# Recurrence and shared tiles of a two-layer AdaLN and mixture-of-experts block in another order, with the high halves of the rows written by ScalarE

### What is the reference?

```python
# layer 0: x = x + ffn0(cond0(x))    (quantised feed-forward network)
# layer 1: x = x + moe(recurrence(x, cond)), with 2 batches of 1024 tokens, D = 256
def recurrence(s, init):                        # W_f, W_i, W_h: 256 x 256
    f = sigmoid(s @ W_f.T + b_f); i = sigmoid(s @ W_i.T + b_i)
    g = f + i + EPS
    new = i / g * (s @ W_h.T + b_h)
    log_ret = log(f / g + EPS); L = cumsum(log_ret, axis=1)
    scaling = exp(L[:, -1:] - padded(L)[:, :-1])   # sums from the end
    return cumsum(scaling * new, axis=1) + exp(L) * init[:, None]

def moe(x):                                     # 8 experts, I = 938, top 2
    out = swiglu(x, shared_gate_up, shared_down)
    probs = softmax(x @ gate_weight.T); top_p, sel = top_k(probs, 2)
    for e in range(8):
        out = out + weight(e) * swiglu(x, gate_up[e], down[e])
    return out
```

### Which lines change?

Batch 1's gate sums and logarithms move from shared tiles 0 and 1 ahead of the tiles, its scans from tiles 2 and 3 to 0 and 1, and the rest one tile earlier or as the tables say. Instead of multiplying by exp(-log g), computed by ScalarE, GpSimd subtracts log g from the backward sums before their exponential is taken. The weight units of the shared expert stand elsewhere between the gates. The first logits move into tile 0, the rows of tiles 4 to 7 into tile 1. A row's high half is written by ScalarE with the row's scale, its low half by VectorE, in the tile loop one tile later than the scale. The maxima of experts 0 and 1 move to tiles 10 to 12 and are spread over the partitions by TensorE, not by GpSimd; their split units go to tiles 13 to 16. The sends go out in two batches of 16 at tiles 9 and 10. The first five routed tiles are written out ahead of the loop on ScalarE and VectorE. The diff, cut:

```diff
-BESIDE = {6: [(0, 0), (0, 1)], 8: [(0, 2)], 10: [(0, 3)], 11: [(1, 0), (1, 1)], 12: [(0, 4)], 13: [(1, 2)],
-          14: [(1, 3)], 15: [(1, 4)]}
...
+MAXIMA = {10: ((0, 0, 1), (0, 0, 0), (0, 1, 1)), 11: ((0, 1, 0), (1, 0, 1), (1, 1, 1)), 12: ((1, 0, 0), (1, 1, 0))}
+OWN = {11: 0, 12: 1}
+HIGH_AT = {13: (((0, 0), (0, 1)), (), ((0, 2), (0, 3))), 14: (((0, 4),), ((0, 5),), ((0, 6), (0, 7))),
+           15: ((), ((1, 0), (1, 1)), ((1, 2), (1, 3))), 16: (((1, 4),), ((1, 5),), ((1, 6), (1, 7)))}
+LOW_AT = {13: ((), ((0, 0),), ((0, 1), (0, 2))), 14: (((0, 3),), ((0, 4),), ((0, 5), (0, 6))),
+          15: (((0, 7),), ((1, 0),), ((1, 1), (1, 2))), 16: (((1, 3),), ((1, 4),), ((1, 5), (1, 6), (1, 7)))}
...
-SENDS = {9 + n: range(8 * n, 8 * n + 8) for n in range(4)}
-SUMS = {0: (4, 5), 1: (6, 7)}
-LOGS, EXPS = 1, 3
-SCANS = (2, 3)
-TERMS = (4, 5)
-TURN = (6, 7)
-EARLY_LOW = (3,)
-LOGITS, CHOOSE, WEIGH, PLACE = 6, 7, 8, 9
-LOGITS_AT = ((2, 0), (6, D))
+SENDS = {9: range(0, T), 10: range(T, TOPK * T)}
+SCANS = (0, 1)
+ROWS = {1: 4, 5: 8, 7: 12}
+EXPS = 2
+TERMS = (3, 4)
+TURN = (5, 7)
+LOGITS, CHOOSE, WEIGH, PLACE = 5, 6, 8, 9
+LOGITS_AT = (6, D)
...
-            def times_inverse(batch, c):
+            def less_sum(batch, c):
                 m = batch * DC + c
                 t = slice(batch * SEQ, (batch + 1) * SEQ)
-                pool.wait_ge(scaled, HALVES * (m + 1))
-                pool.wait_ge(inv_ready, m + 1)
-                G.tensor_tensor(cand[:, c, t], cand[:, c, t], igate[:, c, t], ALU.mult).then_inc(info_ready, 1)
-            for batch in range(BATCH):
-                for c in range(DC):
-                    m = batch * DC + c
-                    for n in (HALVES * m + 1, HALVES * m + 2):
-                        b, _ = rec_at(n - 1)
-                        t = slice(b * BLK, (b + 1) * BLK)
-                        pool.wait_ge(gates_done, n)
-                        G.tensor_tensor(cand[:, c, t], cand[:, c, t], igate[:, c, t], ALU.mult).then_inc(scaled, 1)
-                    if batch == 0:
-                        times_inverse(batch, c)
+                pool.wait_ge(logs_run, 2 * m + 2)
+                G.tensor_tensor(fgate[:, c, t], fgate[:, c, t], gsum_whole(batch, c), ALU.subtract)\
+                    .then_inc(info_ready, 1)
+            def times_gate(n):
+                b, c = rec_at(n)
+                t = slice(b * BLK, (b + 1) * BLK)
+                pool.wait_ge(gates_done, n + 1)
+                G.tensor_tensor(cand[:, c, t], cand[:, c, t], igate[:, c, t], ALU.mult).then_inc(scaled, 1)
+            for n in range(DC * HALVES):
+                times_gate(n)
+            for c in range(DC):
+                less_sum(0, c)
+            for n in range(DC * HALVES, NB * DC):
+                times_gate(n)
...
-                if k in (2, 3):
-                    times_inverse(1, k - 2)
+                if k in SCANS:
+                    less_sum(1, SCANS.index(k))
                 if k >= 2:
                     pool.wait_ge(meta_ready, k - 1)
                     add(k - 2, (k - 2) % RING)
-                for e, step in BESIDE.get(k, ()):
-                    if step == 1:
-                        full_max(e + 1)
...
-            def inverse(batch, c):
-                t = slice(batch * SEQ, (batch + 1) * SEQ)
-                m = batch * DC + c + 1
-                act.wait_ge(logs_ready, m)
-                act.wait_ge(scaled, HALVES * m)
-                A(igate[:, c, t], gsum_whole(batch, c), ACT.Exp, scale=-1.0).then_inc(inv_ready, 1)
...
-            for n in range(2):
-                gates(n)
-                drain_x1r(n)
-            weight_high(SHARED_SLOT, 0, (0,))
-            logs(0, 0)
+            def high_rows(t0, n, scaled_by):
+                act.wait_ge(rows_scaled, scaled_by)
+                for t in range(t0, t0 + n):
+                    halves = rows[:, t, 0:D].bitcast(F16)
+                    A(halves[:, 0:D], hrow[:, t % 4, :], ACT.Copy, scale=rstat[:, 2, t - t0:t - t0 + 1])\
+                        .then_inc(rows_high, 1)
+            gates(0)
+            drain_x1r(0)
+            weight_high(SHARED_SLOT, 0, (0, 1))
+            gates(1)
+            drain_x1r(1)
+            weight_high(SHARED_SLOT, 0, (2, 3))
             gates(2)
             drain_x1r(2)
-            weight_high(SHARED_SLOT, 0, (1,))
-            inverse(0, 0)
+            weight_high(SHARED_SLOT, 0, (4, 5, 6))
             gates(3)
             drain_x1r(3)
-            logs(0, 1)
+            for c in range(DC):
+                logs(0, c)
             exps(0, 0)
-            inverse(0, 1)
-            weight_high(SHARED_SLOT, 0, (2,))
+            weight_high(SHARED_SLOT, 0, (7,))
             gates(4)
             drain_x1r(4)
-            weight_high(SHARED_SLOT, 0, (3,))
             exps(0, 1)
-            weight_high(SHARED_SLOT, 0, (4, 5))
             for n in (5, 6):
                 gates(n)
                 drain_x1r(n)
-            weight_high(SHARED_SLOT, 0, (6, 7))
             drain_rows(0)
+            high_rows(0, 2, 1)
             gates(7)
             drain_x1r(7)
-            drain_rows(4)
+            high_rows(2, 2, 2)
+            for c in range(DC):
+                logs(1, c)
...
+            def high_at(k, place):
+                for e, n in HIGH_AT.get(k, ((), (), ()))[place]:
+                    weight_high(e, e + 1, (n,))
...
+                high_at(k, 0)
+                if k - 1 in ROWS:
+                    high_rows(ROWS[k - 1], 4, 3 + list(ROWS).index(k - 1))
                 sum_h(k)
-                for e, step in BESIDE.get(k, ()):
-                    high_step(e, step, 1)
+                high_at(k, 1)
...
-                for e, step in BESIDE.get(k, ()):
-                    high_step(e, step, 2)
-                if k == LOGS:
-                    for c in range(DC):
-                        logs(1, c)
-                    for c in range(DC):
-                        inverse(1, c)
...
             def own_maximum(v):
-                dve.wait_ge(max_step, v * 2 + 2)
+                dve.wait_ge(max_step, v * 4 + 4)
                 V.tensor_reduce(own_max[:], part_max[:], AX.X, ALU.max).then_inc(wmax_part, 1)
+            def reduce_max(v):
+                dve.wait_ge(max_turned, v)
+                V.tensor_reduce(all_max[0:2, 0:1], max_rows, AX.X, ALU.max).then_inc(max_kept, 1)
...
-            def make_rows(t0):
-                dve.wait_ge(rows_raw, t0 + 4)
-                then(V.tensor_reduce(rstat[:, 0, :], hrow, AX.X, ALU.max, apply_absolute_value=True))
-                then(V.tensor_scalar(rstat[:, 1, :], rstat[:, 0, :], TINY, 1.0 / TOP, ALU.max, ALU.mult))
-                then(V.reciprocal(rstat[:, 2, :], rstat[:, 1, :]))
...
+            def scale_rows(t0, n=4):
+                dve.wait_ge(rows_raw, t0 + n)
+                raw_rows = hrow[:, t0 % 4:t0 % 4 + n, :]
+                then(V.tensor_reduce(rstat[:, 0, 0:n], raw_rows, AX.X, ALU.max, apply_absolute_value=True))
+                then(V.tensor_scalar(rstat[:, 1, 0:n], rstat[:, 0, 0:n], TINY, 1.0 / TOP, ALU.max, ALU.mult))
+                V.reciprocal(rstat[:, 2, 0:n], rstat[:, 1, 0:n]).then_inc(rows_scaled, 1)
...
+            def low_rows(t0, n=4):
+                raw_rows = hrow[:, t0 % 4:t0 % 4 + n, :]
+                r = rows[:, t0:t0 + n, :]
+                for q in range(n):
+                    dve.wait_ge(rows_high, t0 + q + 1)
                     halves = r[:, q, 0:D].bitcast(F16)
-                    ins = V.tensor_scalar(halves[:, 0:D], hrow[:, q, :], rstat[:, 2, q:q + 1], None, ALU.mult)
-                then(ins)
-                for q in range(4):
-                    halves = r[:, q, 0:D].bitcast(F16)
-                    V.scalar_tensor_tensor(halves[:, D:2 * D], hrow[:, q, :], rstat[:, 2, q:q + 1], halves[:, 0:D],
-                                           ALU.mult, ALU.subtract).then_inc(rows_ready, 1)
+                    V.scalar_tensor_tensor(halves[:, D:2 * D], raw_rows[:, q, :], rstat[:, 2, q:q + 1],
+                                           halves[:, 0:D], ALU.mult, ALU.subtract).then_inc(rows_ready, 1)
...
             add_gates(0)
             weight_scales(0)
+            low_halves(SHARED_SLOT, 0, (0,))
             add_gates(1)
-            low_halves(SHARED_SLOT, 0, (0,))
-            run_logs(0, 0)
+            low_halves(SHARED_SLOT, 0, (1, 2, 3))
             add_gates(2)
-            run_logs_back(0, 0)
-            low_halves(SHARED_SLOT, 0, (1,))
+            low_halves(SHARED_SLOT, 0, (4, 5, 6))
             add_gates(3)
-            run_logs(0, 1)
-            run_logs_back(0, 1)
-            low_halves(SHARED_SLOT, 0, (2,))
+            for c in range(DC):
+                run_logs(0, c)
+                run_logs_back(0, c)
             sum_terms(0, 0)
-            low_halves(SHARED_SLOT, 0, (3, 4))
+            low_halves(SHARED_SLOT, 0, (7,))
             sum_terms(0, 1)
-            low_halves(SHARED_SLOT, 0, (5, 6, 7))
```

(197 more changed lines are left out.)

14 lines of the change are left out of this document (2 added, 12 removed).

### Where does the old version spend its time?

One profiled execution on the slowest core, in us unless ns is written; L12 is line 12 of the kernel. 1 busy time (PEld: TensorE's weight loads), 2 busy tenths in 40 slices (PEclk: granted clock), 3 DMA queues, 4 the chain that ended last, 5 costly groups with the idle time before them and its releaser, 6 DMA issues.

```text
span 702.9 us, 12620 instructions
## 1 busy us (share of the span) xinstructions
PE 619.5 (88%) x3728; PEld 386.2 (55%) x3729; DVE 469.1 (67%) x982; ACT 479.0 (68%) x690; POOL 187.9 (27%) x206
## 2 busy tenths in 40 slices
PE   5696989668958899879589999999999999999994
PEld 2342434245435476546356666666666666666663
DVE  2898986793637796786356785767768676743331
ACT  2698937992587636677456978778787886866661
POOL 2060001420015201177722232222222222222222
PEclk9898999866879889999979999999999999999998
DMA  8970013010001163122376626211211212121112
GB/s 290 371 281 0 1 61 139 30 46 16 0 1 16 14 235 121 16 83 90 93 254 193 201 32 199 36 30 30 36 31 30 30 30 37 30 30 23 17 16 22
DMA packets 25872, 56.48 MB, mean 80 GB/s; under 512 B 3024, under 2 KB 22096, under 8 KB 24432
## 3 DMA queue, kind: packets, MB, share of 16 engines
q1 hardware_dynamic: 16320, 44.47, 18.0%
q0 software_dynamic: 9520, 11.61, 10.8%
HBM read 37.18 MB, written 18.89 MB: 80 GB/s over the span
## 4 chain that ended last, share of the span: by engine, by line
PE 62%; DVE 14%; ACT 9%; issue 7%; POOL 5%; DMA 2%; POOLq 0%; SPq 0%; ACTq 0%; DVEq 0%
PE ps L1406 28%; PE ps L1429 15%; PE ps L1440 5%; POOL moved_rows L574 5%; PE ps L1324 4%; PE ps L1359 3%; PE ps L1298 2%; PE ps L1375 2%; DVE weight_slots L940 2%; DVE weight_slots L1032 1%; DVE work L1173 1%; PE ps L1397 1%; DVE weight_slots L936 1%; DVE h_T L1196 1%; DVE weight_slots L933 1%
## 5 line engine op out<-in xcount | busy, mean ns | idle before, releaser
L1406 PE MATMUL ps<-weight_slots,xT 128*128 (+1 forms) x1320 | 281.3, 370 | 15.6 <-ACT xT L736 14.3
L1406 PEld LDWEIGHTS ps<-weight_slots,xT 128*128 128x128 f16 x1320 | 130.6, 99 | 147.7 <-ACT xT L736 13.8
L549 POOL DMA_INDIRECT out_rows<-yb,idx x55 | 87.1, 1584 | 309.3 <-ACT yb L732 241.6
L1429 PE MATMUL ps<-weight_slots,h_T 128*128 (+1 forms) x1155 | 140.3, 278 | 10.6 <-DVE h_T L1199 10.6
L1429 PEld LDWEIGHTS ps<-weight_slots,h_T 128*128 128x128 f16 x1155 | 112.2, 99 | 27.2 <-DVE h_T L1199 6.2
L1173 DVE TENSOR_TENSOR work<-work,ps 128x938 f32<-128x938 f32 x55 | 62.2, 1131 | 85.2 <-PE ps L1406 60.6
L1196 DVE TENSOR_TENSOR h_T<-ps,h_T 128x896 f16<-128x896 f32 x55 | 59.9, 1089 | 52.2 <-ACT h_T L740 52.0
L727 ACT ACTIVATE work<-work 128x938 f32<-128x938 f32 x55 | 54.1, 984 | 41.9 <-DVE work L1173 41.9
L736 ACT ACTIVATE xT<-ps 128x512 f16<-128x512 f16 x55 | 32.8, 597 | 67.3 <-PE ps L1397 67.0
L676 ACT ACTIVATE weight_slots<-weight_slots,wscale (+1 forms) x72 | 64.3, 893 | 4.9 <-DVE weight_slots L959 3.9
L959 DVE SCALAR_TENSOR_TENSOR weight_slots<-weight_slots,wscale (+2 forms) x63 | 65.3, 1038 | 3.0 <-ACT weight_slots L676 0.6
(11 more groups left out here) (197 smaller groups left out, 686.1 us busy)
## 6 DMA issues: line engine op xcount, KB each, us to landing
weight_slots<-in_experts SPq DMA_DIRECT2D x9, 2900.0 KB, 10.9
moved_rows<-weight_slots SPq DMA_DIRECT2D x1, 5070.0 KB, 31.4
xin<-moved_rows SPq DMA_DIRECT2D x39, 130.0 KB, 2.1
weight_slots<-in_x_t SPq DMA_DIRECT2D x4, 512.0 KB, 6.9
out_rows<-work SPq DMA_DIRECT2D x16, 128.0 KB, 1.8
weight_slots<-in_w_in_t SPq DMA_DIRECT2D x1, 1024.0 KB, 11.3
weight_slots<-in_w_out SPq DMA_DIRECT2D x1, 1024.0 KB, 11.6
out_rows<-yb,idx POOLq DMA_INDIRECT x55, 3.8
```

The lines of the kernel that those rows point to most:

```text
L549: G.indirect_dma_start(out, bass.IndirectOffsetOnAxis(ap=idx[:, u:u + 1], axis=0), yb[:, u, :], None, compute_op=ALU.add).then_inc(added, 16)
L1406: ins = M(bank(2 * which + b, 0, HALF), xT[:, part, c, :], Wh[:, bass.ds(at + (a + low * I + b * HALF), HALF)], start=(c == 0 and part == ...
L1429: M(bank(6, 0, D), h_T[:, part, c, :], Wh[:, bass.ds(at + (a + low * DU), D)], start=(c == 0 and part == 0 and low == 0), stop=False)
```

### How long did it take before?

| | |
|---|---|
| median of 3 runs | 707.47 us (707.45 to 707.67) |
| profiled execution, its own time | 704.69 us |
| span of the profile | 702.9 us |
| TensorE busy, instructions | 619.5 us (88%), 3728 |
| VectorE busy | 469.1 us (67%) |
| ScalarE busy | 479.0 us (68%) |
| GpSimd busy | 187.9 us (27%) |
| one maximum of a weight part (VectorE, 36 of them) | mean 1.66 us |
| one high half of a weight unit (ScalarE, 72) | mean 0.89 us |
| one low half of a weight unit (VectorE, 63) | mean 1.04 us |
| mean granted clock of TensorE | 0.937 |

### What happened to the run time?

Slower: a run takes 1.2% more time than it did.

The changed kernel takes 716.71 us, median of 4 runs (709.99 to 717.93), against 707.46 us for the kernel before on the same chip: ratio 1.0122, 95% interval 1.0093 to 1.015, so 1.2% slower. The profiled execution took 715.82 us, its span is 714.0 us against 702.9, 11.1 us more. One of the four executions took 709.99 us; it left no trace, and why it was 6 us shorter than the others stays open.

The account below looks back on a forecast made before the run. TensorE was taken to set the pace from the first routed tile, whose start waits for GpSimd's row sends. Sends about 6.5 us shorter and 4 us earlier made about 10.5 us: 697 us, range 688 to 705.

Parts of the forecast that it names:

- from the first routed tile to the end TensorE sets the pace: Routed tiles: a gate and up product begins every 8.31 us, and nothing in the change shortens that.
- the sends take 6.5 us less: GpSimd's 32 row sends, 51.3 us: with two batches, two stores and the maximum leave the chain, about 6.5 us less.
- the sends start 4 us earlier: Ahead of GpSimd's row sends: logarithms, inverses and gate sums leave the tiles, less what returns; net 4 us earlier sends.
- TensorE has finished the shared tiles when the rows land: Before the first routed tile: condition for the 10.5 us gain; TensorE had finished with 11 us to spare.
- The strongest way to the other side: Tiles 10 to 16: crowded maxima, late stores and split units end shared tiles 14 us later, about 711 us; slower 0.10.

### Why was the prediction wrong?

The main cause of the 1.2% loss is the maximum over partitions for the weights of expert 2. By the change it became GpSimd's first all-reduce after the recurrence's elementwise work, and it came behind the queued stores of finished tiles. In the kernel before, GpSimd's first such all-reduce was that of expert 0, at shared tile 6, where nothing waited for the result at once: VectorE took it up at 279.65 us, 6.8 us after it was there, without having idled for it. GpSimd's timeline there, the store ahead of it and the all-reduce, which ran 10.6 us after VectorE had its part ready:

```profile
252.38 1.57 POOL L549 DMA_INDIRECT out_rows<-yb,idx  x1 [6.96 <-ACT yb L732]
272.31 0.55 POOL L515 PARTITION_ALL_REDUCE all_max<-own_max  x1 [18.36 <-issue]
```

and that of expert 2 came without a gap behind the store of tile 15:

```profile
382.38 1.55 POOL L549 DMA_INDIRECT out_rows<-yb,idx  x1 [2.83 <-DMA out_rows<-yb,idx]
383.42 0.88 POOL L515 PARTITION_ALL_REDUCE all_max<-own_max  x1
```

The change gave experts 0 and 1 to TensorE, so these early all-reduces went away, and expert 2's ran at 396.37 us instead of 383.42, after 6.26 us of idling and behind a store that was itself 6.2 us late. VectorE waited 10.16 us for it, TensorE 7.12 us for what VectorE and ScalarE owed it behind that, and of the 12.25 us by which tile 20 comes late, 10.24 us arise between tiles 16 and 20. With nothing but an unused all-reduce put early, where GpSimd had idled, the idling ahead of expert 2's was gone, tile 20 began 7.0 us earlier, and the kernel took 711.25 us (ratio 1.0082 to the kernel before). With this early all-reduce and the maxima of experts 0 and 1 turned later by TensorE it took 710.06 us (ratio 1.0067), and with expert 2's all-reduce put two stores ahead as well, 699.09 us (ratio 0.9908). So moving that one instruction ahead of two stores, in every pass of the loop, is worth 1.6%.

A second cause lies hidden behind the first: TensorE's waits for the maxima of experts 0 and 1, which bring it late to tile 16. Turning these maxima later, alone, left the kernel at 716.18 us, as TensorE then waited longer for expert 2; the time so won counts only once expert 2's all-reduce comes early.

Point by point:

- That from the first routed tile to the end TensorE sets the pace, and that the change touches nothing there: this was the step that failed, a stretch put at no change that lost 10.24 us. TensorE did set the pace in the trace before, but the prediction took this to be safe. GpSimd's queue holds, in order, the sends, the stores and the all-reduces of later experts, so an edit to the sends and to the early maxima reaches the tiles behind them. The prediction took two stores and a maximum out of the chain of the sends and did not ask where the stores would stand instead, nor which all-reduce would now be the first.
- That the sends take 6.5 us less: right, 43.27 us instead of 51.33, 8.06 us less.
- That the sends start 4 us earlier: wrong, they start 0.4 us later. Tile 0 begins 1.2 us later, since ScalarE drains its rows only behind the logarithms of batch 1 (TensorE waits 9.14 us there, 1.61 us before), and the tiles up to the choice of experts win back no more than that.
- That TensorE has finished the shared tiles when the rows land, as it had before with 11 us to spare: wrong, and the second step that failed. The waits for the maxima of experts 0 and 1 are 14.3 us, and each product after them is slower, 7.26 and 6.98 us instead of 4.97, together 18.6 us. TensorE reaches tile 16's rows at 358.8 us, 4.0 us later than before, where they had been expected 10.5 us earlier.
- The strongest way to the other side, as the prediction saw it, was these maxima and late stores holding buffers, with 711 us from shared tiles that end late. The direction was that of the result, the place was not: with the maxima turned later tile 16 began 7.75 us earlier than in the changed kernel, and the kernel still took 716.18 us (ratio 1.0148), as the wait for expert 2 grew to 12.87 us. Stores were late, but what they held up was the all-reduce behind them: between 300 and 408 us ScalarE waited at most 0.43 us ahead of its writes to the stores' buffers (3.18 us, once, with the maxima turned later).
- That ScalarE writes the rows' high halves shows as no cost: both engines are busy less than before (VectorE 3.6 us, ScalarE 5.6 us), and with the three edits above the kernel is faster than before with this part in place. It was not measured alone.

The Trainium skill, in GPSIMD Engine Reference, section 2.1 (Instruction dispatch), says that the first call to a freshly loaded kernel pays about 6 µs for loading its code, with no instruction in the profile to show it. The trace agrees: GpSimd idles 6.26 us ahead of expert 2's all-reduce, and from the end of its two configuration instructions (390.44 us) to its start the chain of waits shows 5.93 us without any instruction; ahead of the unused all-reduce put early it idled 6.32 us. That code is loaded in this time, no run here shows.

Some things stay open. What each cause costs alone is known from traces more than from medians: the gain of the early all-reduce is 0.4% by ratios, with overlapping intervals, and 5.5 us by the spans. In the changed kernel the store of tile 10 took 12.1 us to land while expert 4's weights were loading, and the median store 3.8 us; that the load is the reason was not tried. Nor was the all-reduce put ahead without the other two edits.

### What carries over to other kernels?

Before work is taken off an in-order queue, list what stands behind it on that queue and which engine waits for it: stores moved out of one chain stand in the next. An engine's first use of another kind of instruction can carry a hidden cost that an early use off the path has been paying; look, when the early use is removed, which later one inherits it. And if an edit that plainly wins time early leaves the end where it was, look for the wait behind it that grew by the same amount.

### What did the runs show of the hardware?

- In the changed kernel and its variants GpSimd idled 6.1 to 6.3 us, with its operand ready, ahead of the first all-reduce over partitions that followed tensor-tensor operations, and not in this way ahead of the next ones, though indirect DMAs and copies stood between them. At expert 0 in the kernel before, while weights were loading, it was 10.1 us from the configuration instruction (262.1 us) to the all-reduce. In the changed kernel the configuration instruction for it stood in the loop and ran 12 times, 0.49 us median; with the early all-reduce added it ran twice, ahead of the loop.
- After the waits of 7.92 and 6.41 us, TensorE's first products ran at half the clock. A table by stretch of the changed kernel (us, TensorE, weight loads, VectorE, ScalarE and GpSimd busy, granted clock, DMA share, GB/s):

```profile
317.30:321.50 4.20, 4.20 (x12) 1.66 (x12) 2.32 (x3) 0.00 (x0) 2.88 (x4) 0.50 0.26 95
321.50:324.40 2.90, 2.90 (x14) 1.32 (x13) 0.00 (x0) 1.04 (x1) 2.32 (x4) 0.92 0.41 51
334.90:338.50 3.60, 3.60 (x11) 1.43 (x11) 0.58 (x4) 0.00 (x0) 2.69 (x4) 0.50 0.26 89
345.70:350.40 4.70, 4.70 (x25) 2.33 (x25) 4.62 (x10) 4.54 (x6) 1.08 (x2) 1.00 0.69 166
```

The granted clock is 0.50, so 1.2 GHz, in the stretches right behind the waits (first and third row), then 0.92 on the mean (second row), and 1.00 (2.4 GHz) in a product with no wait before it. The 24 products of a gate and up pair took 7.26 and 6.98 us instead of 4.97: each of these waits cost 2.0 to 2.3 us more than its own length.
